# A planner's model of TensorE that knows of row halves and of column strips, in an attention kernel on 8 cores

### Which function is being tuned?

```python
x = x + 0.5 * ffn(layernorm(x))
x = x + attn(layernorm(x))
x = x + 0.5 * ffn(layernorm(x))

def attn(x):                      # 16 heads of 8, one k and one v for all heads
    latent = x @ Wc_down          # 128 -> 64
    q = (latent @ Wq_up).reshape(B, T, 16, 8)
    k, v = split(latent @ Wkv_up, 8)
    att = einsum('bthd,bsd->bhts', q, k) / sqrt(8)
    att = softmax(where(causal, att, -inf))
    return einsum('bhts,bsd->bthd', att, v).reshape(B, T, 128) @ Wc_proj

def ffn(x):
    return real(ifft(einsum('bnd,do->bno', fft(x), w))) + bias
```

### What does the change do?

Only the simulation's account of TensorE changes, and one form of sweep 1. The plan now holds a time for each row half. A product of one half starts when that half is free, so products of both halves run side by side. Going from these to the products with v costs .1 us (`TURN_IN`), and back .11 us (`TURN_OUT`). A product with v waits for both halves. Sweep 1 may be written half after half, beginning with the half that is free first, in place of alternating piece by piece. The computed products are the same.

```diff
+TURN_IN, TURN_OUT = .1, .11
...
+        self.half, self.shape = [0.0, 0.0], "rows"
...
+    def whole(self, took):
+
+        start = max(self.pe, *self.half) + (TURN_OUT if self.shape == "strips" else 0.0)
+        self.shape = "rows"
+        self.pe = start + took
+        self.half = [self.pe, self.pe]
+
+    def in_rows(self, f, columns, pieces, after=0.0):
+
+        if self.shape == "strips":
+            self.pe, self.shape = self.pe + TURN_OUT, "rows"
+        start = max(self.pe, self.half[f], after)
+        self.half[f] = start + columns / 2400 + .01 * pieces
+        self.pe = start + (columns / 2400 if pieces > 1 else 0.0) * .8
+        return self.half[f]
...
     # run_job
-        self.pe += PE_TOOK[name]
+        self.whole(PE_TOOK[name])
...
     # run_s1
-        self.items.append(("s1", n))
         own = sum(lo <= P * i < lo + width for i, lo, width, _ in slot)
-        self.pe += (s1_width(slot) + P * own) / 2400 + .02
-        self.red_end.append(self.on("dve", self.pe + HAND, .06 * len(slot) + 2 * s1_width(slot) / 960))
+        columns, pieces = s1_width(slot) + P * own, len(slot) + own
+        if max(self.half) > self.pe + .05 and abs(self.half[0] - self.half[1]) > .05:
+            first = self.half.index(min(self.half))
+            self.items.append(("s1", n, first))
+            self.in_rows(first, columns, pieces)
+            self.in_rows(1 - first, columns, pieces)
+        else:
+            self.items.append(("s1", n, None))
+            at = self.pe
+            self.in_rows(0, columns, pieces)
+            self.pe, self.shape = at, "rows"
+            self.in_rows(1, columns, pieces)
+        self.red_end.append(self.on("dve", max(self.half) + HAND, .06 * len(slot) + 2 * s1_width(slot) / 960))
...
     # run_st
-        self.pe += (width + P * own) / 2400 + .02
+        done = self.in_rows(n % 2, width + P * own, len(S2[UNITS[u][0]][e]) + own)
         slot = self.pv_end[s - PROBS] if s >= PROBS else 0.0
-        self.exp_end.append(self.on("act", max(self.pe + HAND, slot + HAND), EXP_TOOK + width / 1200))
+        self.exp_end.append(self.on("act", max(done + HAND, slot + HAND), EXP_TOOK + width / 1200))
...
     # run_pv
-        self.pe += s2_width(S2[c][e]) / 2 * 4 / 2400 + .05
+        start = max(self.pe, *self.half) + (TURN_IN if self.shape == "rows" else 0.0)
+        self.pe, self.shape = start + s2_width(S2[c][e]) / 2 * 4 / 2400 + .02, "strips"
+        self.half = [self.pe, self.pe]
...
     # sweep1, which now gets (n, first): the pieces of each list of halves in turn
+                for pairs in [range(PAIRS)] if first is None else [[first], [1 - first]]:
+                    for args in S1[c][t]:
+                        last = piece(*args, pairs)
```

More of the change, by code:

```diff
@@ L121, in start_items @@
             ("fill", FILLS[2]), ("job", "z2T", 1), ("post", "z2T", 1), ("fill", FILLS[3]),
-            ("s1", 0), ("job", "q", 1), ("s1", 1), ("job", "kv", 1), ("fill", FILLS[4]),
-            ("s1", 2), ("max", 0), ("post", "q", 1), ("post", "kv", 1), ("fill", FILLS[5]),
+            ("s1", 0, None), ("job", "q", 1), ("s1", 1, None), ("job", "kv", 1), ("fill", FILLS[4]),
+            ("s1", 2, None), ("max", 0), ("post", "q", 1), ("post", "kv", 1), ("fill", FILLS[5]),
             ("job", "mT", 0), ("post", "mT", 0), ("sp", "max", 0), ("fill", FILLS[6]), ("job", "kT", 1), ("post", "kT", 1)]
@@ L666, in eyes, with sweep1 @@
                 return eyes16[half(f), :, :].rearrange("q e t -> q (e t)")
-            def sweep1(n):
+            def sweep1(n, first):
                 u, t = SLOT[n]
@@ L678, in sweep1, with piece @@
                     pe.wait_ge(s1_free, n - 1)
-                for i, lo, width, off in S1[c][t]:
+                def piece(i, lo, width, off, pairs):
                     own = P * i - lo
-                    for f in range(PAIRS):
+                    for f in pairs:
                         at = 512 * f + off
@@ L685, in sweep1 @@
                     if own < width:
-                        for f in range(PAIRS):
+                        for f in pairs:
                             at = 512 * f + off + own
                             last = mm(s1p[n % 2][:, at:at + P], eyes(f), hide16[half(f), :], start=False, stop=True)
+                    return last
+                for pairs in [range(PAIRS)] if first is None else [[first], [1 - first]]:
+                    for args in S1[c][t]:
+                        last = piece(*args, pairs)
                 last.then_inc(s1_ready, 1)
@@ L734, in _ @@
                 if item[0] == "s1":
-                    sweep1(item[1])
+                    sweep1(*item[1:])
                 elif item[0] == "st":
```

### What does the profiler show before the change?

The page is one execution under the profiler, slowest core; times in us unless marked ns, Lnnn a source line. Parts: engine busy times, 40 slices in busy tenths (PEclk is TensorE's granted clock), DMA queues, the critical chain, the costliest instruction groups (busy, mean ns, idle before and its releaser), DMA issues.

```text
span 103.2 us, 2649 instructions; the slowest of 8 cores (100.2 to 103.2 us)
## 1 busy us (share of the span) xinstructions
PE 86.9 (84%) x1056; PEld 53.2 (52%) x1056; DVE 71.2 (69%) x159; ACT 53.6 (52%) x128; POOL 15.4 (15%) x54
## 2 busy tenths in 40 slices
PE   5756797909699779999988999999999899897890
PEld 5745796709458555545543344435354243354780
DVE  5374097992055939999999998999999643432641
ACT  3162501515210128347742996499798897993020
POOL 6508800060000500110010010100100102000110
PEclk9999579997559999999999999999999999999999
DMA  1950000012001020000000000000000000001001
GB/s 7 332 109 0 0 6 0 3 56 72 25 0 54 29 78 0 0 8 2 3 10 2 0 0 0 8 2 0 0 8 0 0 8 0 0 0 57 0 0 51
DMA packets 2139, 2.39 MB, mean 23 GB/s; under 512 B 464, under 2 KB 1744, under 8 KB 2128
## 3 DMA queue, kind: packets, MB, share of 16 engines
q1 hardware_dynamic: 1820, 1.77, 5.6%
q10 hardware_dynamic: 308, 0.46, 1.4%
HBM read 1.16 MB, written 0.26 MB: 14 GB/s over the span
## 4 chain that ended last, share of the span: by engine, by line
PE 39%; DVE 36%; DMA 8%; SPq 5%; issue 5%; ACT 3%; POOL 0%; DVEq 0%; ACTq 0%; POOLq 0%
DVE mx L1026 17%; PE o_ps L727 11%; DVE mx_late L1026 9%; DMA second_sb<-in_second 6%; PE s1p L683 5%; SPq L503 5%; PE st L706 4%; PE misc L634 2%; PE o_ps L547 2%; DMA q_sb<-q_parts 2%; PE misc L641 2%; ACT probs L851 2%; PE s1p L706 2%; DVE o_turned L944 1%; DVE o_turned L1047 1%
## 5 line engine op out<-in xcount | busy, mean ns | idle before, releaser
L1026 DVE TENSOR_REDUCE mx<-s1p 128x2 f32<-128x1024 f32 (+3 forms) x32 | 31.0, 1016 | 8.8 <-PE s1p L688 8.6
L851 ACT ACTIVATE probs<-st 128x512 f32<-128x512 f32 (+1 forms) x54 | 28.4, 562 | 10.0 <-PE st L709 5.4
L727 PE MATMUL o_ps<-probs,v_sb 128*32 128x256 f32 (+3 forms) x384 | 22.7, 334 | 1.0 <-DVE o_turned L1047 0.6
L683 PE MATMUL s1p<-k_sb,q_sb 64*128 64x512 bf16 (+3 forms) x96 | 16.3, 337 | 1.8 <-DMA q_sb<-q_parts 0.8
L706 PE MATMUL st<-q_sb,k_sb 64*128 64x512 bf16 (+3 forms) x65 | 15.6, 329 | 0.4
L727 PEld LDWEIGHTS o_ps<-probs,v_sb 128*32 128x32 f32 x384 | 8.9, 108 | 8.8 <-ACT probs L851 3.6
L536 PE MATMUL st<-ones 128*128 128x128 bf16 x152 | 11.9, 244 | 1.1 <-DVE ones L1039 1.1
L1026 DVE TENSOR_REDUCE mx_late<-s1p 128x2 f32<-128x1024 f32 (+3 forms) x16 | 12.2, 810 | 0.1
L536 PEld LDWEIGHTS st<-ones 128*128 128x128 bf16 x152 | 10.7, 112 | 1.7 <-DVE ones L1039 1.1
L683 PEld LDWEIGHTS s1p<-k_sb,q_sb 64*128 64x128 bf16 x96 | 5.0, 94 | 10.4 <-issue 4.9
L1107 POOL CAST m_parts<-mx 128x8 bf16<-128x8 f32 x8 | 1.5, 191 | 52.2 <-DVE mx L1036 30.9
(11 more groups left out here) (135 smaller groups left out, 108.6 us busy)
## 6 DMA issues: line engine op xcount, KB each, us to landing
x_sb<-in_x SPq DMA_DIRECT2D x2, 256.0 KB, 4.4
q_sb<-q_parts SPq DMA_DIRECT2D x8, 64.0 KB
first_sb<-in_first ACTq DMA_DIRECT2D x1, 256.0 KB, 4.3
q_sb<-q_parts SPq DMA_DIRECT2D x8, 32.0 KB
out<-out_sb SPq DMA_DIRECT2D x2, 128.0 KB, 2.3
third_sb<-in_third ACTq DMA_DIRECT2D x1, 192.0 KB, 6.2
second_sb<-in_second SPq DMA_DIRECT2D x1, 168.0 KB, 6.1
q_sb<-mT SPq DMA_DIRECT2D x7, 4.0 KB
```

The source lines that it names most:

```text
L683: last = mm(s1p[n % 2][:, at:at + width], q_sb[half(f), c, g, i % BSTEPS, :], k_sb[half(f), lo:lo + width], start=True, stop=own >= width)
L727: last = mm(o_ps[32 * h:32 * h + 32, QT * first:BLK_OWN], v_sb[:, j, :], pr, start=(e == 0 and n == 0), stop=(e == len(S2[c]) - 1 and n == ...
L851: nc.scalar.activation(probs[:, s % PROBS, f, 0:width], st_bank[item[2]][:, 0:width], ACT.Exp, scale=SCALE).then_inc(exp_done, 1)
L1026: last = v.tensor_reduce(dst[:, :, i % BSTEPS], s1p[n % 2][:, :].rearrange("p (f w) -> p f w", f=PAIRS)[:, :, off:off + width], axis=AX.X, ...
```

### How long did it take before?

| | before |
|---|---|
| median of 3 runs (range) | 105.45 us (105.42 to 106.61) |
| the profiled execution, its time | 105.07 us |
| its span on its slowest core (all cores: 100.2 to 103.2) | 103.2 us |
| TensorE (PE) busy | 86.9 us, 84% of the span |
| VectorE (DVE) busy | 71.2 us, 69% |
| ScalarE (ACT) busy | 53.6 us, 52% |
| GpSimd (POOL) busy | 15.4 us, 15% |
| maxima of sweep 1 (DVE, two groups) | 31.0 us in 32, 12.2 us in 16 |
| exponentials (ACT, three groups) | 28.4 us in 54, 7.6 us in 14, 6.2 us in 12 |
| products with v (PE) | 22.7 us in 384 |
| chain of waits, by engine | PE 39%, DVE 36%, DMA 8%, DMA queue of SyncE 5%, issue 5%, ACT 3% |

### What was expected?

The prediction took VectorE's maxima to bound 41 to about 80.3 us and TensorE the tail behind it. From 105.45 us it took 0.2 us of waits and 0.5 us of the tail: about 104.7 us, range 103.4 to 106.1 us.

### Did it help?

The kernel now needs 2.0% more time.

The changed kernel takes 106.52 us (median of 4 runs, 105.62 to 106.87), the kernel before 105.44 us (4 runs, 104.33 to 106.61). The medians are 1.08 us apart. The ratio, which leaves out executions in the chip's second, slower state, as the one of 106.61 us before, is 1.0195, with a 95% interval of 1.0124 to 1.0267: about 2.1 us (1.3 to 2.8). So the change made the kernel slower, by somewhere between 1.1 and 2.1 us.

The account below looks back on a forecast made before the run.

Parts of the forecast that it names:

- every instruction stays and only the order can change: Whole kernel: all instructions stay; only the order in which TensorE, and with it the other engines, take them can change.
- a few score products come forward, 0.5 us of the tail: Tail: the new order brings a few score products forward into the stage of the maxima, saving 0.5 us.
- win back the 0.27 us that VectorE waits: Maxima of the first sweep, 41 to about 80.3 us: a better order wins back at most this wait, say 0.2 us.
- The rival: Products with v ahead of awaited sweeps, or in the tail: three at 0.58 us, 107.2 us; slower by over 2%: 0.08.
- VectorE's maxima bound the main stage: From 41 to about 80.3 us: VectorE busy 6.97 of 7.00 and 8.21 of 8.30 us; no order shortens that work.
- The new durations are nearer to the chip: Product with v to next sweep product: 0.58 us on chip, 0.56 in the new model, 0.48 in the old.

### Why was the prediction wrong?

The forecast was 104.7 us, slightly faster, with at most 106.1 us. The kernel took 106.5 us.

**The main cause: fillers.** The planner of the changed kernel puts 46 filler products between the first and the last unit where it put 28. Between the first maximum of the main stage and the last product with v, where the cores of an execution agree within 0.08 us, the change cost 1.40 us. Taking 18 fillers out of the changed kernel gave back 0.77 us of it. Putting 18 into the kernel before, with its order untouched, cost 1.48 us there. The other 0.63 us lie in the order, 0.56 of them in its first half: with 28 fillers, the changed order up to sweep 22 and the old one behind it still lost 0.56 us. The two parts do not simply add: with 46 fillers the old order lost as much as the new one. All of this holds for that part of the execution. In the time of the slowest core, 18 more fillers in the old order could not be told from none (ratio 1.0036, interval 0.9987 to 1.0086), so how much of the slower time is theirs stays open.

**Where the fillers come from.** The planner fills what it takes for idle time, from its clock of TensorE to the next item that is ready. In the kernel before, each sweep and score product moved that clock by its full length. In the changed one a score product or a sweep moves the times of the row halves that it uses, and where it is of one piece the clock itself stays where the product starts. The running product is then counted as idle time. If the idle time is counted from the latest of the clock and the two halves, the same plan, in the same order, holds 31 fillers in place of 46, so 15 of the 18 come from this count; that is worked out by building the plan, and this kernel was not run. This was the step that failed first: the prediction said that every instruction stays and only the order can change, although the fillers are items of the plan whose number depends on the clock that the diff rewrites.

**The step "a few score products come forward, 0.5 us of the tail" failed.** They went back. Counted from the first maximum of the stage, the first exponential of the fourth unit starts 0.88 us later than before, and the exponentials near the end of the stage 1.6 to 2.1 us later; the tail then had 13.68 us of exponentials between 80.3 and 95 us and not 12.59. The prediction took a better knowledge of durations for a better order. The planner takes what is ready by its own clock, sweeps before score products. At the fourth unit the old clock had the score product ready 0.02 us before a sweep; the new clock has it ready 0.45 us behind the sweep, so the sweep now stands ahead. On the chip it was the other way round: from the copy of the unit's maxima and the 1.74 us that the kernel before needed behind it, the score product was ready about 0.7 us before the sweep started (an estimate). The sweep waited 0.41 us for VectorE, and the score product stood behind it. That this one place makes the 0.56 us of the first half is read from the trace and was not tried by itself. The Trainium skill, in TensorE: Matmul & The Clock Gate, section "The mechanism", has products start and end strictly in the order of the program; the trace agrees, as the sweep started at 56.75 us and the score product at 57.29.

**The step "win back the 0.27 us that VectorE waits" failed.** It waited 1.20 us for sweeps in the changed kernel: 0.23, 0.38, 0.24 and 0.35. With 18 fillers fewer 0.58 us of this were left.

**The rival named the wrong cause.** The prediction's way to a slower kernel was products with v ahead of sweeps that VectorE waits for, three of them for 1.7 us. Two such places existed, with waits of 0.38 and 0.35 us. With both sweeps moved ahead of these products the waits went, a later one grew from 0.24 to 0.60 us, and the kernel lost 0.16 us more.

**What held.** VectorE's maxima bound the main stage where it does not wait for a sweep (7.00 of 7.00 us busy between 65 and 72 us) and TensorE the tail (14.23 of 14.70 us). The new durations are nearer to the chip: a product group with v of 256 columns and the sweep behind it start 0.58 us apart, where the new model has 0.56 and the old one 0.48. The Trainium skill, in TensorEngine Tiling (Array Packing), under "Key Properties", says that changing the tiling mode drains TensorE. The trace agrees: in the kernel before, a product of 512 columns on one row half is followed by the next product of that half after 0.22 us (56.34 to 56.56 us), and by a product with v, in column strips, after 0.32 us (52.94 to 53.26 us), at the same granted clock of 1.00. The half-after-half form of 13 sweeps changed nothing: with it undone alone the time from the first maximum to the last product with v was the same, 58.03 us.

### What carries over to other kernels?

When a diff changes a clock or a cost in code that builds the program, list every decision that reads it, fillers and waits included, and compare the instruction counts of the two programs before arguing about order. A truer cost model does not by itself improve a planner that takes whatever is ready: check the order it makes, above all whether an item that will wait stands ahead of one that could run. Where the time of the slowest core scatters by more than the effect, measure the part between two fixed instructions on every core.

### What did the runs show of the hardware?

Between two fixed instructions the cores of one execution agree within 0.08 us over 42 us, and the means of two programs that differ only in the form of 13 sweeps within 0.01 us, while the part ahead scatters by 3 to 4 us among cores. A filler of 128 columns is not free on an engine that is 95% busy (38.09 of 40.00 us between 40 and 80 us in the changed kernel): 18 of them, 1.0 us by the 0.056 us between two in a row, cost 1.48 us in one order and 0.77 us in the other. Why the old order loses more than the fillers' own time is not shown. Nor did these 18 buy any clock: from 40 to 80 us the granted clock was 1.00 with 46 fillers and with 28. Removing a wait of 0.38 us that the profile shows moved it to the next sweep (0.24 to 0.60 us) and gained nothing.
